# A macaron layer with delta-rule attention: powers and sums of a series in one 128-column matmul, and a weight loaded later in pieces

### What is the reference?

```python
x = x + 0.5 * ffn(layernorm(x))       # 1024 -> 1024, low-rank delta folded in
x = x + attn(layernorm(x))
x = x + 0.5 * ffn(layernorm(x))
# attn: q, k, v through projection and a short convolution of 4 taps, then per head
def step(S, inp):
    qt, kt, vt, bt, gt = inp
    S = S * exp(gt)
    kS = einsum('bhd,bhde->bhe', kt, S)
    S = S + bt * kt (outer) (vt - kS)
    o = einsum('bhd,bhde->bhe', qt, S) * D ** -0.5
# o -> rms norm -> * silu(gate) -> @ Wproj.T
```

### What does the change do?

At level k, one matmul of 128 columns per head and chunk has the transposed power E1 as its stationary operand and [power | sum] as its moving one, side by side in the new tile ES; its result lies in bank PA. Level 0 has only the power (64 columns), levels 4 and 5 only the sum (64 columns), levels 1 to 3 both. The transposed power goes into bank PB by its own matmul of 64 columns. VectorE's one addition per level now writes both the next power (plus a block of zeros) and the next sum in levels 1 to 3, 512 columns wide instead of 256; ScalarE evicts the transposed power alone (256 columns instead of 512), and in level 0 the power too, by an instruction of its own. Each level waits for both evictions of the one before. The transposes "1" move from behind level 5 to ahead of level 4. The load of wp leaves the start: 4 of 8 pieces are issued at the head of period 1, 4 at the head of period 2.

```diff
-        EE = [sb(f"EE{i}", [128, 2, 4, 64], BF16) for i in range(2)]
-        St = [sb(f"St{i}", [128, 4, 64], BF16) for i in range(2)]
+        ES = [sb(f"ES{i}", [128, 4, 192], BF16) for i in range(2)]
+        E1 = [sb(f"E1_{i}", [128, 4, 64], BF16) for i in range(2)]
...
+        def powers(k):
+            return ES[k % 2][:, :, 64:128]
+        def sums(k):
+            return ES[k % 2][:, :, 128:192]
...
             def p_level(q, k):
-                ee = EE[k % 2]
+                width = slice(64 if k < 4 else 128, 128 if k == 0 else 192)
+                at = slice(width.start - 64, width.stop - 64)
+                for h in range(4):
+                    for c in range(2):
+                        cr = slice(c * 64, (c + 1) * 64)
+                        i = e.matmul(out=PA[cr, h * 128 + at.start:h * 128 + at.stop], lhsT=E1[k % 2][cr, h, :],
+                                     rhs=ES[k % 2][cr, h, width], start=True, stop=True)
+                if k > 0:
+                    i.then_inc(s_levS, 1)
                 if k < 5:
                     for h in range(4):
                         for c in range(2):
                             cr = slice(c * 64, (c + 1) * 64)
-                            if k < 4:
-                                e.matmul(out=PB[cr, h * 64:(h + 1) * 64], lhsT=ee[cr, 1, h, :], rhs=ee[cr, 0, h, :],
-                                         start=True, stop=True)
-                        for c in range(2):
-                            cr = slice(c * 64, (c + 1) * 64)
-                            i = e.matmul(out=PB[cr, 256 + h * 64:256 + (h + 1) * 64], lhsT=ee[cr, 0, h, :],
-                                         rhs=ee[cr, 1, h, :], start=True, stop=True)
+                            i = e.matmul(out=PB[cr, h * 128:h * 128 + 64], lhsT=powers(k)[cr, h, :],
+                                         rhs=E1[k % 2][cr, h, :], start=True, stop=True)
                     i.then_inc(s_levE, 1)
-                if k > 0:
-                    if k == 1:
-                        e.wait_ge(s_S0, q + 1)
-                    else:
-                        e.wait_ge(s_St, 5 * q + k - 1)
-                    for h in range(4):
-                        for c in range(2):
-                            cr = slice(c * 64, (c + 1) * 64)
-                            i = e.matmul(out=PA[cr, h * 64:(h + 1) * 64], lhsT=ee[cr, 1, h, :],
-                                         rhs=St[(k - 1) % 2][cr, h, :], start=True, stop=True)
-                    i.then_inc(s_levS, 1)
...
                 if live(w):
                     if w == 0:
-                        e.wait_ge(ldp, 16)
+                        e.wait_ge(ldp, 128)
                     e.wait_ge(s_og, 2 * (w + 1))
                     token_major("wp0", w, og, wp, 0)
...
-                if live(q):
-                    e.wait_ge(s_EE, 6 * q + 5)
-                    p_level(q, 4)
-                if live(w):
-                    token_major("wp1", w, og, wp, 1)
-                if live(q):
-                    e.wait_ge(s_EE, 6 * q + 6)
-                    p_level(q, 5)
                 if live(n1):
                     e.wait_ge(s_z, upto(a))
                     e.wait_ge(s_hb["1"], upto(n1))
                     transposes("1", n1)
+                if live(q):
+                    e.wait_ge(s_EE, 6 * q + 5)
+                    e.wait_ge(s_St, 5 * q + 3)
+                    p_level(q, 4)
+                if live(w):
+                    token_major("wp1", w, og, wp, 1)
+                if live(q):
+                    e.wait_ge(s_EE, 6 * q + 6)
+                    e.wait_ge(s_St, 5 * q + 4)
+                    p_level(q, 5)
...
             def s_level(q, k):
                 e.wait_ge(s_levS, 5 * q + k)
-                e.tensor_tensor(out=(TT[q % 2] if k == 5 else St[k % 2])[:, :, :], in0=PA[:, 0:256],
-                                in1=St[(k - 1) % 2][:, :, :], op=Alu.add).then_inc(s_St, 1)
+                if k == 5:
+                    i = e.tensor_tensor(out=TT[q % 2][:, :, :], in0=PP8[:, 0:4, 64:128], in1=sums(k), op=Alu.add)
+                elif k == 4:
+                    i = e.tensor_tensor(out=sums(k + 1), in0=PP8[:, 0:4, 64:128], in1=sums(k), op=Alu.add)
+                else:
+                    i = e.tensor_tensor(
+                        out=ES[(k + 1) % 2][:, :, 64:192].rearrange("q h (t i) -> q h t i", t=2),
+                        in0=PP8[:, 0:4, :].rearrange("q h (t i) -> q h t i", t=2),
+                        in1=ES[k % 2][:, :, :].rearrange("q h (t i) -> q h t i", t=3)[:, :, 0:3:2, :], op=Alu.add)
+                i.then_inc(s_St, 1)
...
             def ee_of(q, k):
                 e.wait_ge(s_levE, 6 * q + k + 1)
                 if k == 0:
-                    e.activation(out=EE[0][:, 1, :, :], in_=PB[:, 0:256], func=Act.Copy).then_inc(s_EE, 1)
-                elif k == 5:
-                    e.activation(out=EE[1][:, 1, :, :], in_=PB[:, 256:512], func=Act.Copy).then_inc(s_EE, 1)
+                    i = e.activation(out=E1[0][:, :, :], in_=PB[:, 0:256], func=Act.Copy)
                 else:
-                    if k == 2:
-                        e.wait_ge(s_S0, upto(q))
-                    e.activation(out=EE[k % 2][:, :, :, :], in_=PB[:, :], func=Act.Copy).then_inc(s_EE, 1)
+                    if k == 1:
+                        i = e.activation(out=powers(1), in_=PP8[:, 0:4, 0:64], func=Act.Copy)
+                    i = e.activation(out=E1[k % 2][:, :, :], in_=PP8[:, 4:8, 0:64], func=Act.Copy)
+                i.then_inc(s_EE, 1)
...
-            for name, dst, done in [("wbgT", wbg, ldkv), ("wkvT", wkv, ldkv), ("wqT", wq, ldq), ("wgT", wg, ldg),
-                                    ("wpT", wp, ldp)]:
+            for name, dst, done in [("wbgT", wbg, ldkv), ("wkvT", wkv, ldkv), ("wqT", wq, ldq), ("wgT", wg, ldg)]:
                 e.dma_start(out=dst[:, :], in_=dr[name][:, :]).then_inc(done, 16)
...
             for p in PERIODS:
                 a, n1, q, s, w = p, p + 1, p - 1, p - 2, p - 3
+                if p in (1, 2):
+                    for cb in range(4 * p - 4, 4 * p):
+                        e.dma_start(out=wp[:, cb * C:(cb + 1) * C], in_=dr["wpT"][:, cb * C:(cb + 1) * C]).then_inc(ldp, 16)
                 if live(n1) and n1 > 0:
                     add_bias_in(n1)
```

More of the change, by code:

```diff
@@ L127, in build_program @@
         PPr = PP[:, :].rearrange("q (r w) -> q r w", r=2)
+        PP8 = PP[:, :].rearrange("q (m w) -> q m w", m=8)
         wf = sb("wf", [128, 8 * C], BF16)
@@ L375, in p_e0 @@
                         cr = slice(c * 64, (c + 1) * 64)
-                        i = e.matmul(out=PB[cr, h * 64:(h + 1) * 64], lhsT=EE[0][cr, 0, h, :], rhs=id2[cr, :],
+                        i = e.matmul(out=PB[cr, h * 64:(h + 1) * 64], lhsT=powers(0)[cr, h, :], rhs=id2[cr, :],
                                      start=True, stop=True)
@@ L504, in pe_program @@
                     e.wait_ge(s_EE, 6 * q + 2)
+                    e.wait_ge(s_S0, upto(q))
                     p_level(q, 1)
@@ L511, in pe_program @@
                     e.wait_ge(s_EE, 6 * q + 3)
+                    e.wait_ge(s_St, 5 * q + 1)
                     p_level(q, 2)
@@ L523, in pe_program @@
                     e.wait_ge(s_EE, 6 * q + 4)
+                    e.wait_ge(s_St, 5 * q + 2)
                     p_level(q, 3)
@@ L531, in pe_program @@
                     s_second(s, 1)
+                if live(n1):
+                    e.wait_ge(s_z, upto(a))
+                    e.wait_ge(s_hb["1"], upto(n1))
+                    transposes("1", n1)
                 if live(q):
                     e.wait_ge(s_EE, 6 * q + 5)
+                    e.wait_ge(s_St, 5 * q + 3)
                     p_level(q, 4)
@@ L612, in dve_program @@
             e.memset(Sdec[:, :, :], 0.0)
+            for b in range(2):
+                e.memset(ES[b][:, :, 0:64], 0.0)
             e.memset(Sbd[:, :, :], 0.0)
@@ L851, in dve_program @@
                     e.wait_ge(s_DbS, upto(a))
-                    e.tensor_tensor(out=EE[0][:, 0, :, :], in0=PPr[:, :, 0:128],
-                                    in1=DbS[:, :, :].rearrange("q (r p) i -> q r (p i)", r=2),
+                    e.tensor_tensor(out=powers(0).rearrange("q (r p) i -> q r p i", r=2),
+                                    in0=PPr[:, :, 0:128].rearrange("q r (p i) -> q r p i", p=2),
+                                    in1=DbS[:, :, :].rearrange("q (r p) i -> q r p i", r=2),
                                     op=Alu.mult).then_inc(s_Et, 1)
@@ L1105, in gp_program @@
                     e.wait_ge(s_Et, upto(a))
-                    e.tensor_tensor(out=St[0][:, :, :], in0=EE[0][:, 0, :, :], in1=over_heads(id2[:, :]),
+                    e.tensor_tensor(out=sums(1), in0=powers(0), in1=over_heads(id2[:, :]),
                                     op=Alu.add).then_inc(s_S0, 1)
```

### Where does the old version spend its time?

How to read it: one execution, slowest core, us unless ns; L and a number is a source line. 1 busy time by engine, 2 the same in 40 slices (tenths; PEclk the granted TensorE clock), 3 DMA queues, 4 the chain that set the end, 5 groups by cost and what they waited for, 6 DMA issues and landing times.

```text
span 2131.6 us, 88723 instructions; the slowest of 8 cores (2121.4 to 2131.6 us)
## 1 busy us (share of the span) xinstructions
PE 1986.0 (93%) x32220; PEld 1434.4 (67%) x32532; DVE 1420.2 (67%) x4042; ACT 1157.1 (54%) x2178; POOL 1325.5 (62%) x1741
## 2 busy tenths in 40 slices
PE   4589999999999999999999999999999999999985
PEld 1566777777677677777767767777776676677752
DVE  5257666766766776676676677667767667666753
ACT  0355555555655555565555555556555555555541
POOL 2256666667666666666766666666676666666553
PEclk9799999999999999999999999999999999999997
DMA  9411211221221221122122122112212212211210
GB/s 208 95 41 54 72 51 59 73 61 50 71 71 48 63 72 57 52 73 67 44 71 71 48 63 72 58 53 72 67 45 70 72 50 61 72 58 52 63 37 30
DMA packets 84264, 136.91 MB, mean 64 GB/s; under 512 B 16490, under 2 KB 65642, under 8 KB 83328
## 3 DMA queue, kind: packets, MB, share of 16 engines
q1 hardware_dynamic: 81888, 123.42, 19.7%
q0 software_dynamic: 1088, 7.67, 2.2%
q10 hardware_dynamic: 864, 0.13, 0.0%
HBM read 53.80 MB, written 33.55 MB: 41 GB/s over the span
## 4 chain that ended last, share of the span: by engine, by line
PE 85%; issue 4%; DMA 4%; SPq 2%; DVE 2%; ACT 1%; POOL 1%; ACTq 0%; DVEq 0%; POOLq 0%
PE D L308 28%; PE D L317 26%; PE D L331 5%; PE TR L338 4%; DMA taps<-raw 3%; PE PP L387 3%; PE PP L402 2%; PE O L439 2%; PE PP L391 2%; PE O L467 2%; SPq L1135 1%; PE SB L431 1%; PE SB L435 1%; DMA brow<-ffn_b 1%; PE SB L447 1%
## 5 line engine op out<-in xcount | busy, mean ns | idle before, releaser
L308 PE MATMUL D<-wf,hT 128*128 128x512 bf16 x1861 | 451.8, 385 | 26.2 <-issue 19.5
L308 PEld LDWEIGHTS D<-wf,hT 128*128 128x128 bf16 x2048 | 186.8, 99 | 201.3 <-issue 15.9
L1019 POOL TENSOR_SCALAR rs<-mv 128x1 f32<-128x1 f32 x192 | 43.4, 226 | 429.2 <-DVE mv L637 429.2
L878 ACT ACTIVATE hb<-xr,rs 128x1024 bf16<-128x1024 f32 x192 | 237.6, 1238 | 105.2 <-POOL rs L1025 104.7
L317 PE MATMUL D<-hT,wq 128*128 128x128 bf16 x4096 | 255.9, 222 | 0.0
L912 ACT ACTIVATE EE<-PP 128x512 bf16<-128x512 f32 x256 | 152.4, 595 | 189.7 <-PE PP L391 170.9
L317 PE MATMUL D<-hT,wg 128*128 128x128 bf16 x4096 | 250.1, 219 | 2.8 <-DVE gate L656 2.8
L317 PEld LDWEIGHTS D<-hT,wg 128*128 128x128 bf16 x4096 | 230.4, 98 | 32.0 <-issue 26.4
L308 PE MATMUL D<-wp,og 128*128 128x512 bf16 x899 | 215.7, 380 | 28.5 <-issue 14.5
L317 PEld LDWEIGHTS D<-hT,wq 128*128 128x128 bf16 x4096 | 237.1, 99 | 2.6
L883 ACT ACTIVATE hT<-TR 128x1024 bf16<-128x1024 bf16 x128 | 131.1, 1024 | 188.1 <-PE TR L338 188.1
(11 more groups left out here) (165 smaller groups left out, 4477.0 us busy)
## 6 DMA issues: line engine op xcount, KB each, us to landing
xr<-x SPq DMA_DIRECT2D x64, 512.0 KB, 4.0
out<-xr SPq DMA_DIRECT2D x64, 512.0 KB, 3.0
taps<-raw SPq DMA_DIRECT2D x384, 65.5 KB, 2.0
taps<-raw SPq DMA_DIRECT2D x384, 65.4 KB, 2.1
xr<-ffn_WT SPq DMA_DIRECT2D x5, 512.0 KB, 11.1
wq<-wqT POOLq DMA_DIRECT2D x1, 2048.0 KB, 28.4
wg<-wgT POOLq DMA_DIRECT2D x1, 2048.0 KB, 39.7
wp<-wpT POOLq DMA_DIRECT2D x1, 2048.0 KB, 52.1
```

Source lines behind the costliest of these rows:

```text
L308: i = e.matmul(out=D[b][:, :], lhsT=act_T[:, cb, :], rhs=w[:, cb * C + nh * 512: cb * C + (nh + 1) * 512], start=(cb == 0), stop=(cb == 7))
L878: e.activation(out=hb[k][:, :], in_=xr[n % XB][:, :], func=Act.Identity, scale=rs[k][:, 1:2], bias=rs[k][:, 2:3]).then_inc(s_hb[k], 1)
```

### How long did it take before?

| | |
|---|---|
| time, median of 3 | 2136.66 us (2135.65 to 2137.32) |
| profiled execution: time, span of the slowest core | 2133.37 us, 2131.6 us |
| TensorE matmul busy | 1986.0 us (93%) |
| VectorE busy | 1420.2 us (67%) |
| ScalarE busy | 1157.1 us (54%) |
| GpSimd busy | 1325.5 us (62%) |
| granted TensorE clock, mean of this core | 0.982 |
| DMA | 136.91 MB, mean 64 GB/s |

### Faster or slower?

Change in run time: +0.28%.

The changed kernel took 2142.76 us (2140.71 to 2147.01) against 2136.72 us: ratio 1.0028, 95% interval 1.0016 to 1.0041. It is slower by 6 us, where 18 us less were forecast. Some executions of any kernel on this chip are disturbed (half of the cores show a lower granted clock), and all times and ratios here are of undisturbed ones.

The account below looks back on a forecast made before the run. TensorE, busy for 93% of the span, was taken to bound the kernel. Start -9 us and levels -9 us, together -18 us, gave 2118 us, range 2106 to 2131.

Parts of the forecast that it names:

- the levels' half: Six levels of each period: matmul savings -8 us, first residual -6 us, new waits +5 us; sum -9 us.
- The taps land 12 us earlier, 3 us are given back: Start: without wp the first convolution's taps land about 12 us earlier; 3 us returned in periods 1 and 2; -9 us.
- 24 x 15 ns becomes 8 x 25 + 8 x 15 ns, 40 ns a level: TensorE's matmuls in levels 1 to 3: 40 ns less per level, 3 levels, 64 periods, -8 us.
- The first residual gains time, -6 us; new waits, +5 us: Before the second projection half: moved transposes save -6 us; short waits on VectorE and the transposes' earlier input cost +5 us.
- VectorE runs late: Levels 1 to 3: each longer eviction is waited for, 49 us against 26 us gained, about 2160 us; slower 0.06.

### Why was the prediction wrong?

The forecast was 2118 us, 18 us faster; measured were 2142.8 us, 6 us slower. The sum had two halves of 9 us each, one for the start and one for the levels of the series. Roughly 12 us of the miss are taps that land late in the steady periods, for which the sum had no term; 9 us are the gain at the start, which was given back; 5 to 6 us are the levels' half, of which 2.5 to 3.5 us came. (These are means of all cores, the 24 us is the slowest core's, so the sum is rough.)

**The main cause, a term that the sum put at nothing: the last taps of a period land late.** The sum gave 5 us to new waits on VectorE and on the transposes' input and nothing to DMA in the steady periods. The third convolution of a period needs taps that are spread by DMA, 2 us from issue to landing, and they are there 0.7 us ahead of it in the median period without a fetch. When a fetch of TensorE's own instructions (16.4 KB, 1 us of one DMA engine) starts 15.4 to 18.2 us into the period, they land 0.8 us later on average, and the convolution waits, with the gate behind it: a late period, one in which this convolution waits over 0.1 us for its taps, takes 31.98 us on average, one on time 31.21 us. Late were 131 of the 172 periods with such a fetch and 16 of the 276 without. The change took 48 of 1084 instructions per period out of TensorE's stream, which moved the places of the fetches: they creep through the period instead of jumping, so that late periods come in bands, and three times as many fall into the stretch. Late are 18.4 periods of 56 per core instead of 4.1, and periods 4 to 63 took 1855.5 us instead of 1847.5 us.

That the place of the fetches is the cause was shown by 128 empty waits of TensorE once ahead of the first period, which change no period: the bands of late periods moved from 9 to 16, 29 to 37 and 51 to 59 to 19 to 26 and 40 to 51, and the time fell by 6.0 us. That late taps are the loss was shown by moving this convolution 1.1 us back: the changed kernel had no late period, its periods 4 to 63 took 23.3 us less and it took 2118.4 us. About 59 x 0.11 = 6.5 us of the 23.3 are the shorter period of that order, and the other 17 are late taps and what follows from them. Not shown is why the fetches of the same instructions go out 2 us earlier than in the kernel before (16.4 to 18.3 us into the period instead of 19.3 us and later), which is what makes them so many.

The Trainium skill ("Runtime: NRT & Kernel Launch", Instruction fetch mechanics) says that instructions come in blocks of 16 KiB, 256 instructions, over a DMA queue of the sequencer, and that crossing a block is mostly hidden. The first agrees with this trace (3072 instructions fewer, 12 fetches fewer, 16.4 KB each). The second holds for the sequencer, which is not seen to wait, but not for the data transfers beside it: the taps land 0.8 us later.

**"The taps land 12 us earlier, 3 us are given back": the gain was right, the give-back wrong.** Period 1 began 10.9 us earlier (80.1 us against 91.0 us). By period 4 only 0.4 us was left. With the pieces alone, on the old levels, it was 10.9 us and then 2.3 us. I had reckoned with 6 us of transfers in each of periods 1 and 2 and assumed that 3 of the 12 us would show. 10.5 us showed: the first pieces put 1 MB ahead of the taps, and TensorE waited 7.0 us for them in period 1 and 2.4 us in period 2 (8.4 us on the mean core, 1.3 us before the change). It cost more than the wait. Stretches of the changed kernel's core 4 (us, then the busy time of TensorE, weight loads, VectorE, ScalarE and GpSimd, granted clock, DMA share, GB/s):

```profile
90.00:96.00 6.00, 0.00 (x0) 0.00 (x0) 0.56 (x4) 1.32 (x2) 0.00 (x0) 0.69 1.09 249
96.00:100.00 4.00, 2.80 (x48) 2.36 (x48) 0.66 (x3) 1.44 (x4) 0.00 (x0) 0.50 0.23 71
100.00:104.00 4.00, 4.00 (x50) 3.68 (x47) 1.39 (x8) 0.92 (x2) 1.18 (x2) 0.50 0.02 4
```

The DMA engines are full from 90 to 96 us, TensorE stands idle, and the clock that it is granted falls to the lower of its two levels, 0.50, for the 8 us after. The kernel before had low stretches in its first periods too, but from the start of period 1 to 200 us TensorE was busy at the lower level for 13.1 us there and for 22.7 us in the changed kernel (means of 8 cores). At half the clock the 9.6 us more are about 5 us lost, an estimate.

**"24 x 15 ns becomes 8 x 25 + 8 x 15 ns, 40 ns a level": right.** This is the step from 24 matmuls of 64 columns to 8 of 128 and 8 of 64. A level took 0.46 us instead of 0.50 where it stands alone, 0.03 to 0.04 us in each of the three levels.

**"The first residual gains time, -6 us; new waits, +5 us": the wait went, the time did not.** The forecast took 14 us of waiting for VectorE's first residual from one core's list of waits. That core's trace lacks one matmul per period there; on cores with all records TensorE was idle for 0.12 us per period, 7 us in all. That idle time went. But from the four matmuls 64 rows deep ahead of this part to the projection block behind it TensorE took 3.36 us before and 3.40 us after, with no wait left in it. The moved transposes, 128 x 128, now stand between matmuls of 64 x 64: they start 0.32 us after the matmuls ahead of them, where level 4 started 0.12 to 0.18 us after the same matmuls, and they take 0.55 us where they took 0.46 us. That these changes of tile ate the gain is argued from the timeline; no run isolated it. The Trainium skill (TensorEngine Tiling (Array Packing), Key Properties) says that a change of tiling mode drains TensorE; the longer gaps agree with it. So the shortest period became 0.04 us shorter and the mean period on time 0.06 us, 2.5 to 3.5 us in all, where 9 us were counted.

**"VectorE runs late", the strongest way to the slower side, did not happen.** The widened eviction took 0.69 us, as forecast, and TensorE waited for it 3.5 us in the whole kernel, 4 times, most of it in the first periods. What made the kernel slower was not an engine but a transfer.

**What stays open.** The new levels with wp loaded at the start took 2135.5 us and 2137.4 us in two runs, the old levels with the pieces 2133.5 us, the kernel before 2135.1 and 2135.5 us beside them, and both changes together 2142.8 us and 2143.4 us. Levels and pieces together cost 6 to 7 us more than the levels alone; 6.5 more late periods per core were seen with them in one pair of runs and 2.3 in the other. What in the pieces makes taps late long after they are loaded isn't known.

### What carries over to other kernels?

Ask of every transfer that a full engine needs how much earlier than needed it lands, and what else can move at that time. Taps that landed 0.7 us early were made late by one instruction fetch, worth 0.8 us of delay, and 1.1 us more of slack was worth 17 of 2143 us here. Before counting a wait as time to be gained, see whether cores with all their records show it too: 14 us of waiting on one core were 7 us of idle time on another. A load moved out of a crowded start is paid again where it lands if it is issued ahead of transfers on the critical path. And when two kernels differ by a few tenths of a per cent, list the length of every period before looking at the mean: a few long ones, in bands, tell another story than all being a little longer.

### What did the runs show of the hardware?

- TensorE's instructions are fetched in blocks of 256 (1536 weight loads and 1536 matmuls fewer, 12 fetches fewer), 16.4 KB each. When such a fetch started 15.4 to 18.2 us into a period, the last taps, of 65 KB per issue, landed at 20.08 us instead of 19.24 us on average, and 131 of 172 periods were late against 16 of 276.
- The fetches of the same 76 instructions started behind 19.3 us of the period in the kernel before (132 of 136) and between 16.4 and 18.3 us in the changed one (105 of 152), with 48 instructions per period fewer ahead of them.
- An always satisfied wait of TensorE between matmuls of 512 columns isn't free: 24 of them made a block of 8 matmuls 2.88 us long instead of 1.90 us, 41 ns each.
- Eight matmuls of 128 columns in 64 x 64 tiles start 21 ns apart ((0.25 - 0.10) / 7), those of 64 columns about 15 ns.
